# First attention of a quantised ViT tower: head-masked queries by DMA, value rows in two parity tiles, rounding by integer addition

**Profiler page.** The page is one execution under the profiler, slowest core; times in us unless marked ns, Lnnn a source line. Parts: engine busy times, 40 slices in busy tenths (PEclk is TensorE's granted clock), DMA queues, the critical chain, the costliest instruction groups (busy, mean ns, idle before and its releaser), DMA issues.

```text
span 645.7 us, 11355 instructions
## 1 busy us (share of the span) xinstructions
PE 444.7 (69%) x3761; PEld 407.6 (63%) x3761; DVE 314.4 (49%) x1081; ACT 225.8 (35%) x527; POOL 203.0 (31%) x178
## 2 busy tenths in 40 slices
PE   6968551221461326999999962899997733999993
PEld 6845451121161315999999961899996533888992
DVE  3685569995938693222222216265552852222221
ACT  0245386565010052544445420324323001443541
POOL 0360514310100074454555232444421103333321
PEclk9986765555555555999999995887885755999997
DMA  8400000000030051888888433000000046699470
GB/s 318 134 0 1 0 2 1 1 1 2 0 115 1 1 160 47 216 204 205 222 212 227 87 57 113 1 1 1 3 3 2 24 130 176 171 295 262 125 221 18
DMA packets 35397, 60.65 MB, mean 94 GB/s; under 512 B 10000, under 2 KB 26048, under 8 KB 35232
## 3 DMA queue, kind: packets, MB, share of 16 engines
q1 hardware_dynamic: 28272, 49.66, 26.5%
q0 software_dynamic: 6896, 10.31, 7.7%
q10 hardware_dynamic: 192, 0.22, 0.1%
HBM read 51.32 MB, written 8.85 MB: 93 GB/s over the span
## 4 chain that ended last, share of the span: by engine, by line
PE 44%; DVE 25%; issue 9%; DMA 8%; SPq 5%; ACT 5%; POOL 2%; DVEq 0%; ACTq 0%; POOLq 0%
PE psum L709 13%; PE psum L720 7%; PE psum L768 5%; DMA B<-in_f_b 5%; PE psum L561 4%; DVE R L1331 3%; PE psum L818 2%; PE psum L642 2%; PE psum L488 2%; PE psum L508 2%; PE psum L528 2%; DMA R<-x_rows,gidx 2%; DVE stats L1113 2%; DVE XN L1136 1%; DVE R L1427 1%
## 5 line engine op out<-in xcount | busy, mean ns | idle before, releaser
L709 PE MATMUL psum<-XTG,W 96*128 96x128 f32 x1032 | 127.9, 282 | 4.1 <-DMA B<-in_f_b 4.0
L709 PEld LDWEIGHTS psum<-XTG,W 96*128 96x128 f32 x1032 | 123.4, 198 | 6.3 <-DMA B<-in_f_b 6.0
L961 ACT ACTIVATE R<-psum,B 128x128 f32<-128x128 f32 x258 | 75.9, 365 | 107.1 <-PE psum L709 107.1
L720 PE MATMUL psum<-W,R 128*128 128x192 f32 x516 | 90.9, 326 | 1.3 <-ACT R L961 1.2
L1471 DVE TENSOR_TENSOR OB<-psum,B 128x192 f32<-128x192 f32 x43 | 15.4, 357 | 156.6 <-PE psum L720 156.6
L720 PEld LDWEIGHTS psum<-W,R 128*128 128x128 f32 x516 | 82.9, 190 | 1.8 <-ACT R L961 1.4
L381 POOL TENSOR_TENSOR R<-R,first 96x888 bf16<-96x888 bf16 (+1 forms) x32 | 58.1, 1834 | 58.1 <-DVE R L1183 29.7
L433 POOL DMA_INDIRECT y_rows<-OB,sidx x26 | 41.3, 1588 | 62.6 <-DVE OB L1473 62.2
L419 POOL DMA_INDIRECT R<-x_rows,gidx x43 | 42.3, 983 | 47.7 <-DVE sidx L1439 25.5
L561 PEld LDWEIGHTS psum<-R 96*111 96x111 f32 (+1 forms) x384 | 37.9, 182 | 6.9 <-issue 6.6
L561 PE MATMUL psum<-R 96*111 96x37 f32 (+1 forms) x384 | 38.4, 256 | 5.4 <-DVE XT L837 5.4
(11 more groups left out here) (223 smaller groups left out, 714.3 us busy)
## 6 DMA issues: line engine op xcount, KB each, us to landing
W<-in_f_w SPq DMA_DIRECT2D x58, 576.0 KB, 4.1
B<-in_f_b SPq DMA_DIRECT2D x28, 96.0 KB, 4.5
x_rows<-XN SPq DMA_DIRECT2D x2, 864.0 KB, 4.3
R<-in_patches SPq DMA_DIRECT2D x2, 768.0 KB, 7.8
awp<-in_a_wp SPq DMA_DIRECT2D x2, 576.0 KB, 12.5
R<-in_patches SPq DMA_DIRECT2D x1, 1152.0 KB, 12.3
y_rows<-zero SPq DMA_DIRECT2D x1, 864.0 KB, 16.6
y_rows<-H SPq DMA_DIRECT2D x1, 864.0 KB, 6.0
```

The source lines that it names most:

```text
L709: last = pe.matmul(PS[:, 2 + 2 * j + f // 3, 128 * (f % 3):128 * (f % 3 + 1)], W1[j][:, k, 128 * f:128 * (f + 1)], XTG[j][:, k, :], start= ...
L720: last = pe.matmul(PS[:, 6 + j, 0:D], HT[j][:, f, :], W2[j][:, f, :], start=(f == 0), stop=(f == FT - 1))
L961: act.activation(HT[j][:, f, :], PS[:, 2 + 2 * j + f // 3, 128 * (f % 3):128 * (f % 3 + 1)], func, bias=B1[j][:, f:f + 1], scale=1.0).then ...
```

**Timings so far.**

| what | before |
|---|---|
| median of 3 runs | 647.32 us (644.9 to 649.35) |
| time of the profiled execution | 647.54 us |
| its span | 645.7 us |
| PE busy | 444.7 us (69%) |
| DVE busy | 314.4 us (49%) |
| ACT busy | 225.8 us (35%) |
| POOL busy | 203.0 us (31%) |
| share of the ending chain | PE 44%, DVE 25%, issue 9%, DMA 8% |

**Computes.**

```python
h = x @ fake_quant(qkv_w, w_qkv_scale).T + qkv_b
h = fake_quant(h, a1_scale)
qkv = h.reshape(B, N, 3, H, D).transpose(2, 0, 3, 1, 4)
q, k, v = (qkv[0], qkv[1], qkv[2])
attn = jnp.einsum('bhnd,bhmd->bhnm', q, k) * D ** (-0.5)
attn = fake_quant(attn, attn_scale)
exp_int, exp_int_sum = int_softmax(attn, attn_scale)
softmax_out = jnp.round(exp_int_sum / exp_int)
rounds = log_round(softmax_out)
mask = rounds >= 2.0 ** BITS_S
qlog = jnp.clip(rounds, 0.0, 2.0 ** BITS_S - 1.0)
p = jnp.where(mask, 0.0, 2.0 ** (-qlog))
out = jnp.einsum('bhnm,bhmd->bhnd', p, v)
out = out.transpose(0, 2, 1, 3).reshape(B, N, C)
out = fake_quant(out, a2_scale)
out = out @ fake_quant(proj_w, w_proj_scale).T + proj_b
out = fake_quant(out, a3_scale)
```

**Patch.**

- The queries are stored by chunk (QB), and SyncE copies them with six DMAs a chunk, one for each head row of 16 partitions, into QBD0, which GpSimd has cleared once. GpSimd no longer multiplies by the head mask here.
- The value rows lie in two tiles V0[0] and V0[1], one for the even and one for the odd heads, zero elsewhere. Two matmuls add into one result. The pair mask, the tile CF and VectorE's additions of its halves are gone; ScalarE writes C8 itself in three pieces, and GpSimd copies it to CB0.
- ScalarE makes one denominator in place of two parts; VectorE makes the comparison with 2/3 first, adds as integers, and masks the upper halves of the sums as 16-bit numbers (TH); ScalarE's Relu writes PB.
- S[0] to S[8] are named QS, WS, ES, YS, AS and BS, several of them in two buffers.
- VectorE takes the value tiles of the last three image groups out of PSUM, and half of the turned value rows.
- Image groups are 4, 4, 8, 8, 8 images in place of 4, 8, 8, 8, 4. The orders of all engines are written anew. Scores use PSUM banks 0 and 1 alone.
- Semaphores of the layer norms are shared across layers.

```diff
-IMG_CHUNKS = [(0, 4), (4, 8), (12, 8), (20, 8), (28, 4)]
-CHUNK_OF = [0, 1, 1, 2, 2, 3, 3, 4]
+IMG_CHUNKS = [(0, 4), (4, 4), (8, 8), (16, 8), (24, 8)]
+CHUNK_OF = [0, 1, 2, 2, 3, 3, 4, 4]
...
-        QKV_BANKS = (0, 1), (4, 7)
+        QKV_BANKS = [(0, 1), (2, 4), (2, 3), (2, 3), (2, 3)]
+
+        ACT_TAKES = [6, 6, 4, 4, 4]
...
+            sp.wait_ge(s["mem_ready"], 5)
+            for c in range(NCH):
+                sp.wait_ge(L[0]["k_ready"], 2 * CHUNK_OF[c] + 1)
+                if c >= 2:
+                    sp.wait_ge(L[0]["scores_done"], c - 1)
+                for h in range(6):
+                    sp.dma_start(QBD0[c % 2][DH * h:DH * (h + 1), :, :, h, :],
+                                 QB[DH * h:DH * (h + 1), c, :, :].rearrange("p m (b n) -> p m b n", n=N)
+                                 ).then_inc(L[0][f"qbd_in{c % 2}"], 16)
...
+            pool.memset(QBD0W, 0.0).then_inc(s["mem_ready"], 1)
+            pool.memset(V0W, 0.0).then_inc(s["mem_ready"], 1)
...
+            for c in range(NCH):
                 pool.wait_ge(l["sum_ready"], c + 1)
-                if c >= 1:
-                    pool.wait_ge(l["p_ready"], c)
-                pool.tensor_tensor(S[6][:], S[3][:], sm[1][:, :].unsqueeze(2).broadcast_to([QR, ST, N]),
+                if c >= 2:
+                    pool.wait_ge(l["b_ready"], c - 1)
+                pool.tensor_tensor(YS[c % 2][:], ES[:], sm[1][:, :].unsqueeze(2).broadcast_to([QR, ST, N]),
                                    ALU.mult).then_inc(l["y_ready"], 1)
-
-            for c in range(NCH):
-                pool.wait_ge(l["k_ready"], 3 * CHUNK_OF[c] + 1)
-                if c >= 2:
-                    pool.wait_ge(l["scores_done"], c - 1)
-                mask_heads(QBD0[c % 2], QKB, c, l)
-                if c == 0:
-                    rsqrt(0, (1, 2))
-                if c >= 2:
-                    shares(c - 2)
-            for c in range(NCH - 2, NCH):
-                shares(c)
+                if c >= 3:
+                    gather_context(c - 3)
+            for c in range(NCH - 3, NCH):
+                gather_context(c)
...
+                    for hp in range(NH // 2):
+                        r = 32 * (hp % 3)
+                        for k in range(2):
+                            last = pe.matmul(CT0P[r:r + 32, b % 2, b // 2, hp // 3, :],
+                                             V0[k][o:o + N, 2 * c + b // 2, 32 * hp:32 * (hp + 1)],
+                                             PT0[o:o + N, b // 2, N * (2 * hp + k):N * (2 * hp + k + 1)],
+                                             start=(k == 0), stop=(k == 1), skip_group_check=True)
...
+            scores0(0)
+            qkv(1)
+            transposes(0, 1)
+            pe.wait_ge(l["qk_evac"], 12)
+            transposes(0, 2)
+            qkv(2, range(0, 4))
+            scores0(1)
+            qkv(2, range(4, 6))
+            value_rows0(0)
+            scores0(2)
+            qkv(3, range(0, 4))
+            scores0(3)
+            turn_probs(0)
+            qkv(3, range(4, 6))
+            context0(0)
+            scores0(4)
+            qkv(4, range(0, 4))
+            turn_probs(1)
+            qkv(4, range(4, 6))
+            context0(1)
+            for c in range(2, NCH):
+                if c in (2, 3, 4):
+                    value_rows0(c - 1)
+                if c + 3 < NCH:
+                    scores0(c + 3)
+                turn_probs(c)
+                context0(c)
...
+            def denominators(c):
 
                 act.wait_ge(l["y_ready"], c + 1)
                 if c >= 1:
-                    act.wait_ge(l["add_ready"], c)
-                act.activation(S[4][:], S[6][:], ACT.Identity, bias=cst[0:QR, B62:B62 + 1],
-                               scale=2.0 ** -63).then_inc(l["ab_ready"], 1)
-                act.activation(S[5][:], S[6][:], ACT.Identity, bias=0.0, scale=3 * 2.0 ** 64).then_inc(l["ab_ready"], 1)
...
+            def shares(c):
+
+                act.wait_ge(l["t_ready"], c + 1)
+                if c >= 2:
+                    act.wait_ge(l["pt_done"], c - 1)
+                act.activation(flat(PB[c % 2]).bitcast(i16), TH[:].bitcast(i16), ACT.Relu).then_inc(l["p_ready"], 1)
...
+                for k in range(2):
+                    x = [y[0:N, :, :].rearrange("p q (h k d) -> p q h k d", k=2, d=DH)[:, :, :, k, :]
+                         for y in (V0[k][:, 4 * u:4 * u + 4, :], V0P)]
+                    act.activation(x[0], x[1], ACT.Copy).then_inc(l["v_act"], 1)
...
+                x = CT0P[0:CK, :, :, :, :].rearrange("p e q m n -> p q e m n")
+                for m in range(2):
+                    o = C8[:, m, BC * NP * c:BC * NP * (c + 1)].rearrange("p (q e n) -> p q e n", q=2, e=2)
+                    act.activation(o, x[:, :, :, m, 1:N], ACT.Copy, scale=cst[0:CK, AL_C:AL_C + 1]).then_inc(l["ctx_evac"], 1)
...
+            for c in range(1, NCH):
+                if c >= 2:
+                    shares(c - 2)
+                if c >= 3:
+                    evac_context(c - 3)
+                denominators(c - 1)
+                if c == 1:
+                    evac_scores(2)
+                if c + 1 < NCH:
+                    quotients(c + 1) if c > 1 else (quotients(1), quotients(2))
+                if c in (1, 3):
+                    take_qkv((c + 5) // 2, 0, 4)
+                if c >= 2:
+                    evac_probs(c - 2)
+                if c in (1, 3, 4, 5):
+                    value_rows((0, None, 1, 2, 3)[c - 1])
+                if c + 2 < NCH:
+                    evac_scores(c + 2)
...
+            def take_values(g):
+
+                b0, nb = IMG_CHUNKS[g]
+                for m in range(ACT_TAKES[g], 6):
+                    dve.wait_ge(l["qk_done"], 6 * g + m + 1)
+                    dve.tensor_scalar(QK8[:, m, N * b0:N * (b0 + nb)], PS[0:CK, QKV_BANKS[g][m % 2], 0:nb * N], col(AL_QKV, CK),
+                                      bqk[0][:, m:m + 1], ALU.mult, ALU.add).then_inc(l["v_evac"], 1)
...
+            def remainders(c):
 
                 dve.wait_ge(l["q_ready"], 2 * c + 1)
...
+                then(dve.scalar_tensor_tensor(ES[:], QS[c % 2][:].bitcast(i32), col(X0, c_), XI[c % 2][:], ALU.mult, ALU.add))
+                then(dve.scalar_tensor_tensor(ES[:], ES[:], col(BI, c_), ES[:], ALU.add, ALU.mult))
+
+            def complements(c):
+
+                dve.wait_ge(l["a_ready"], c + 1)
+                step(dve.tensor_scalar(AS[:].bitcast(i32), AS[:].bitcast(i32), -1, None, ALU.bitwise_xor))
+                if c >= 1:
+                    dve.wait_ge(l["t_ready"], c)
+                dve.scalar_tensor_tensor(BS[:], YS[c % 2][:], 2.0 / 3.0, YS[c % 2][:], ALU.is_gt, ALU.add).then_inc(l["b_ready"], 1)
...
+            def ratios(c):
+
+                settle()
+                dve.wait_ge(l["b_ready"], c + 1)
+                dve.tensor_tensor(BS[:].bitcast(i32), AS[:].bitcast(i32), BS[:].bitcast(i32), ALU.add).then_inc(l["d_ready"], 1)
...
-            def powers(c):
...
-                dve.tensor_tensor(S[8][:].bitcast(i32), S[4][:].bitcast(i32), S[5][:].bitcast(i32), ALU.add).then_inc(l["add_ready"], 1)
-                yield
-                dve.wait_ge(l["add_ready"], c + 1)
-                step(dve.tensor_scalar(S[8][:].bitcast(i32), S[8][:].bitcast(i32), -(1 << 23), None, ALU.bitwise_and))
-                yield
-
-                step(dve.scalar_tensor_tensor(S[8][:], S[8][:], 2.0 ** -15, S[8][:], ALU.is_ge, ALU.mult))
-                yield
-                if c >= 2:
-                    dve.wait_ge(l["pt_done"], c - 1)
-
-                dve.scalar_tensor_tensor(PB[c % 2][:], S[6][:], 2.0 / 3.0, S[8][:], ALU.is_gt, ALU.max).then_inc(l["p_ready"], 1)
...
-            def evac_context(c):
-
-                dve.wait_ge(l["ctx_evac"], 4 * c + 4)
-                for e in range(2):
-                    dve.tensor_tensor(C8[:, c, e, :], CF[:, e, 0, :], CF[:, e, 1, :], ALU.add).then_inc(l["cf_used"], 1)
+            def exponents(c):
+
+                dve.wait_ge(l["d_ready"], c + 1)
+                if c >= 1:
+                    dve.wait_ge(l["p_ready"], c)
+                dve.tensor_scalar(TH[:], DHI, 0xFF80, None, ALU.bitwise_and).then_inc(l["t_ready"], 1)
+
+            def value_rows(u):
+
+                dve.wait_ge(l["v_done"], u + 1)
+                for k in range(2):
+                    x = [y[64:64 + N, :, :].rearrange("p q (h k d) -> p q h k d", k=2, d=DH)[:, :, :, k, :]
+                         for y in (V0[k][:, 4 * u:4 * u + 4, :], V0P)]
+                    dve.tensor_copy(x[0], x[1]).then_inc(l["v_dve"], 1)
...
+            for c in range(1, NCH):
+                if c == 1:
+                    take_values(2)
+                    spread_qkv(2, (2,))
                 if c + 1 < NCH:
-                    alternate(powers(c), exponentials(c + 1))
-                else:
-                    alternate(powers(c))
-                if c + 2 < NCH:
-                    differences(c + 2)
...
```

(149 more changed lines are left out.)

186 lines of the change are left out of this document (77 added, 109 removed).

**Effect.** New time over old: 0.9561, so faster.

The changed kernel takes 619.96 us as a median (616.52 to 627.55), against 647.54 for the kernel before in the same comparison. The ratio is 0.9561, with a 95% interval of 0.9514 to 0.9609: 28 us faster. A second comparison gave 0.9536 (0.9496 to 0.9575).

The account below looks back on a forecast made before the run. VectorE was taken to bound the first attention. 11.3 + 6.1 + 8 - 6.7 = 18.7 us, plus 2 us for new orders, gave 647.3 - 20.7 = 626.6, say 626 us, range 612 to 639 us.

Parts of the forecast that it names:

- VectorE sets the pace up to the projection: First attention, up to the projection's start at 162.23 us: VectorE sets the pace, 11.8 us between two writes of the probabilities.
- GpSimd's masks going: First attention: GpSimd loses 28.6 us of masking, so VectorE's casts and clamps run faster, estimated at 4 us each.
- The context additions and ScalarE's wait ahead of them: First attention: 16 additions of context halves leave VectorE, 7.1 us of work and 4.2 of waiting, together 11.3 us.
- One rounding operation less: First attention, VectorE's rounding: the comparison of 6.1 us in eight operations is gone.
- the new work on VectorE: First attention: VectorE gains six value evacuations and eight copies of value rows, about 0.48 us each, 6.7 us.
- The new orders: First attention: shorter image groups and new orders interleave TensorE's projections with the scores, put at another 2 us.
- DMA copies in small pieces: First attention: six DMAs a chunk of 74-byte pieces could stretch 11.8 to 15 us, giving 673 us; slower by over 1%: 0.05.
- Behind the projection nothing changes: After the first attention, from the projection on: no change in time was forecast.

**Why the prediction was right in its range and sized its terms wrongly.**

The main cause: GpSimd no longer multiplies the first attention's queries by the head mask. While its masks ran, several of VectorE's operations took longer: a clamp of 0.37 us took 1.68. With DMA copies in place of the masks and little else changed, the kernel before became 24.6 us faster, of a whole gain of 27.6 us in one comparison and 30.1 in the other; with the masks put back in place of the copies, the changed kernel lost 18.9 us. With the copies left in and the masks beside them as work that nothing waits for, VectorE's busy time in the attention rose from 73.2 to 86.4 us, so the masks' place in GpSimd's queue is not their only cost.

The time fell into the forecast range partly by luck. The sum had 8 us for the masks and 12.7 us for all the rest (11.3 + 6.1 - 6.7 + 2). Measured, the masks' going was worth 24.6 us and the rest behind it 5.4: one term far too small, the others too large, and the two errors in part cancelled. In the other order, the rest first and then the masks, the two are worth 11.2 and 18.9 us.

- *VectorE sets the pace up to the projection, 626 us forecast.* Right in direction and range. The stretch shortened by 22.9 us in the profiles and VectorE's busy time in it by 22.5 (95.75 to 73.22 us). The time was 619.96 us; the forecast gain of 20.7 us was too small against 27.6 measured.
- *GpSimd's masks going is worth about 8 us, in casts and clamps.* This is the term that was mis-sized: alone it is worth 24.6 us. The estimate took two of the operations that the masks hold up, and these came near it: with the copies alone the casts fell from 11.7 to 5.4 us and the clamps from 6.9 to 3.0, together 10.2 us. It left out the others. The additions of context halves fell from 7.1 to 4.1 us, the three exponential steps on int32 and f32 from 942 to 992 ns each to 828 to 835, and the subtractions a little (1145 to 1057 ns); in all VectorE lost 16.5 us of busy time. It also left out GpSimd's queue: one chunk's shares, ready at 64.9 us, started at 70.87 behind a mask, with ScalarE and TensorE waiting for 6.3 and 6.9 us, and the copies alone took 6.4 us off VectorE's idle time, which fits this wait.
- *The context additions and ScalarE's wait ahead of them are worth 11.3 us.* Over-sized, as far as the runs show. With two additions a chunk put back as dead work, the kernel lost 5.2 us, with intervals that overlap. Part of their length was the masks' doing: with the copies alone the same 16 additions take 299 ns in place of 483. The wait did not go with them: the changed kernel's idle time of VectorE in the attention is 29.8 us, against 30.2 before.
- *One rounding operation less is worth 6.1 us, the new work on VectorE costs 6.7.* As busy time both come near. The five rounding operations (3.7 + 6.2 + 3.7 + 6.1 + 6.2 = 25.9 us before) became four of 3.7 + 6.1 + 6.1 + 4.3 = 20.2, 5.7 us less, and evacuating values and copying value rows take 3.2 + 2.5 = 5.7 us. What they are worth as time was not tried one by one. Added to the copies, all the rest of the change comes to 5.4 us, against 6.0 us less of VectorE's busy time (79.25 to 73.22), and in the attention of the profiles to 0 or 3.7 us: with the copies alone the projection behind the attention starts at 139.3 us, and with the whole change at 139.3 or 135.6.
- *The new orders bring 2 us by interleaving TensorE's projections.* Not shown, as no run tried them alone. They also cost: in the changed kernel 16 projection matmuls, 8.5 us at the low clock (0.50 granted), stand in TensorE's queue before the sixth chunk's scores, and VectorE idles for 8.4 us between 76.9 and 94.3 us. In a second profile eight of the 16 ran at the high clock, 2.23 us in place of 4.26, and the projection behind the attention started 3.7 us sooner.
- *DMA copies in small pieces might stretch the chunk's period to 15 us.* They did not: the copies land in 2.0 us (median) and the period fell from 11.8 to 9.2 us.
- *Behind the projection nothing changes.* The change leaves that part alone, but its time varies. In the kernel before it took 483.5 us; in the changed kernel's two profiles it took 486.4 us with a granted clock of TensorE of 0.768 over the span and 477.6 with 0.789; with the copies alone it took 486.8 us at 0.780. So the clock does not order these times; what sets them stays open, and some us of the measured gain can lie there.

**What to carry to other kernels.**

Compare the shortest and the longest instance of one VectorE operation on one size, here 374 and 1676 ns for the clamps of the kernel before. Where they lie far apart, look in the timeline for what GpSimd does during the long ones, since such a wait is booked as busy time. Before rewriting VectorE's arithmetic, take GpSimd's elementwise work out of its way, for instance by DMA copies into a tile that was cleared once. And ask of each in-order queue which short, urgent operation stands behind a long one that waits for something else: here a 1.2 us multiplication stood 6 us behind a mask for a later chunk.

**What the runs showed of the hardware.**

- The spread between the eight executions of the changed kernel goes roughly with TensorE's granted clock: 629.3 us at 0.761, 627.55 at 0.768, 619.49 at 0.773, 620.43 at 0.776, 619.22 at 0.779, 617.75 at 0.781, 616.52 at 0.783 and 615.10 at 0.789. It is no rule: the kernel before with the copies alone took 623.01 us at 0.778 and 627.95 at 0.780. A difference of 5 us between two kernels needs several executions of each.
